# Causal mask added by VectorE while it takes each head's row extreme, in place of mask matmuls

### Which function is being tuned?

```python
q_lat = einsum('bqhd,hdl->bhql', q, k_eff)
attn = einsum('bhql,bkl->bhqk', q_lat, c_kv) / sqrt(hs)      # hs = 16, so a factor of 0.25
attn = where(tril(ones((T, T))), attn, -inf)                 # T = 164
attn = softmax(attn, axis=-1)
y_lat = einsum('bhqk,bkl->bhql', attn, c_kv)
```

### What does the change do?

VectorE's `tensor_tensor_reduce` adds the mask to a head's scores as it reads them from PSUM, writes the sum to SBUF and takes the row extreme of it: eight of them over 128 x 164 (a half of the round, four heads each) and four over 72 x 72 replace the four passes. The query weights are scaled by -0.25, so scores come out negated, the extreme is a minimum, the mask is 0 or 1e30, and the exponential is taken with scale -1 and the row minimum as bias per partition; so it becomes twelve instructions, one to a head and half. One semaphore per round becomes three counts (texts of element 0, texts of element 1, patches), both from VectorE to ScalarE and from ScalarE to TensorE. The mask matmuls go. Before the first round VectorE writes the negated mask to float32 tiles once.

```diff
@@ -718,19 +718,12 @@
             def score(n, p, g, b):
 
                 if b == 0:
-                    after(pe, s_shifted, n)
-                    for i in range(4):
-                        pe.matmul(ps[:, i, 0:2 * (STEP + NPATCH)].rearrange("p (g n) -> p g n", g=2)[:, :, 0:NTXT],
-                                  identb[:], maskb[:, 0:2 * NQ].rearrange("p (g n) -> p g n", g=2)[:, :, NPATCH:NQ],
-                                  start=True, stop=False, skip_group_check=True)
-                        pe.matmul(ps[0:PROWS, i, PP:PP + 128].rearrange("p (g n) -> p g n", g=2)[:, :, 0:NPATCH],
-                                  identb[:, 0:PROWS], maskp[:].rearrange("p (g n) -> p g n", g=2),
-                                  start=False, stop=False, skip_group_check=True)
+                    after(pe, s_masked, 3 * n)
                 keys = kT[p][g % 2]
                 for i in range(4):
                     r = slice(32 * i, 32 * i + 32)
                     pe.matmul(ps[:, i, STEP * b:STEP * b + NQ], qT[p][r, g // 2, b * SECOND:b * SECOND + NTXT],
-                              keys[r, g // 2, b * NQ:(b + 1) * NQ], start=False, stop=True, skip_group_check=True)
+                              keys[r, g // 2, b * NQ:(b + 1) * NQ], start=True, stop=True, skip_group_check=True)
                 if b == 1:
                     for i in range(4):
                         r = slice(32 * i, 32 * i + 32)
@@ -739,18 +732,21 @@
                             ps[0:PROWS, i, PP:PP + 128].rearrange("p (g n) -> p g n", g=2)[:, :, 0:NPATCH],
                             qT[p][r, g // 2, patches_of],
                             keys[r, g // 2, patches_of].rearrange("p (g n) -> p g n", g=2),
-                            start=False, stop=True, skip_group_check=True)
+                            start=True, stop=True, skip_group_check=True)
                     last.then_inc(s_scores, 1)
 
-            def turn_texts(b, rp):
-
+            def turn_texts(b, rp, n):
+
+                pe.wait_ge(s_probs, 3 * n - 2 + b)
                 for i in range(4):
                     last = pe.transpose(ps[:, 4 + b, i * NTXT:(i + 1) * NTXT],
                                         Pt[rp][:, i, b * (STEP + NPATCH):b * (STEP + NPATCH) + NTXT], ident[:])
                 last.then_inc(s_p_tr, 1)
 
-            def turn_patches(half, rp):
-
+            def turn_patches(half, rp, n):
+
+                if half == 0:
+                    pe.wait_ge(s_probs, 3 * n)
                 for m in range(2):
                     i = 2 * half + m
                     at = m * PTW
@@ -957,15 +953,12 @@
                 if k == 0:
                     pe.wait_ge(s_q_cp, j + 1)
                     pe.wait_ge(s_k0_cp, j + 1)
-                    if at == 0:
-                        pe.wait_ge(s_ld_mask, 32)
                 if k == 2:
                     pe.wait_ge(s_k1_cp, j + 1)
                 score(n, par, k, 0)
                 score(n, par, k, 1)
                 before_texts(j, k, par, at)
                 if not no_prev:
-                    pe.wait_ge(s_probs, n)
                     after(pe, s_yt, q)
                     if k == 0 and at > 1:
                         pe.wait_ge(s_xnT_cp, e + 1)
@@ -976,11 +969,11 @@
                             pe.wait_ge(s_ag_ev, e + 2)
                     if k == 2 and at:
                         pe.wait_ge(s_y_ev, 2 * c + 2)
-                    turn_texts(0, rp)
-                    turn_texts(1, rp)
+                    turn_texts(0, rp, n)
+                    turn_texts(1, rp, n)
                     before_patches(j, k, at)
-                    turn_patches(0, rp)
-                    turn_patches(1, rp)
+                    turn_patches(0, rp, n)
+                    turn_patches(1, rp, n)
                     weigh_values(q, prev_par, pg)
                 after_values(j, k, par, at)
 
@@ -1205,10 +1197,17 @@
                      ps[:, bank + 1, 0:D].rearrange("p (h d) -> p h d", d=HD)).then_inc(s_v_cp, 1)
 
             def probs(n, rp):
-                act.wait_ge(s_shifted, n + 1)
-                act.activation(two(Pt[rp], 0, STEP, NQ), two(Pt[rp], 0, STEP, NQ), ACT.Exp, scale=0.25)
-                act.activation(two(Pp[rp][0:PROWS], 0, 64, NPATCH), two(Pp[rp][0:PROWS], 0, 64, NPATCH), ACT.Exp,
-                               scale=0.25).then_inc(s_probs, 1)
+                for b in range(2):
+                    act.wait_ge(s_masked, 3 * n + b + 1)
+                    for i in range(4):
+                        r = Pt[rp][:, i, STEP * b:STEP * b + NQ]
+                        last = act.activation(r, r, ACT.Exp, scale=-1.0, bias=low[rp][:, b, i:i + 1])
+                    last.then_inc(s_probs, 1)
+                act.wait_ge(s_masked, 3 * n + 3)
+                for i in range(4):
+                    r = Pp[rp][0:PROWS, i, :].rearrange("p (g n) -> p g n", g=2)[:, :, 0:NPATCH]
+                    last = act.activation(r, r, ACT.Exp, scale=-1.0, bias=lowp[rp][:, i:i + 1])
+                last.then_inc(s_probs, 1)
 
             def pt_out(q, b):
                 act.wait_ge(s_p_tr, q + 1)
@@ -1245,8 +1244,8 @@
             embed_out(2)
             act.wait_ge(s_ld_prep, 16 * 7)
             for a in range(2):
-                copy(wuq.rearrange("p (a i r n) -> p a i r n", a=2, r=2, n=HD)[:, a],
-                     by_round(p_wuq)[:, a].rearrange("p r i n -> p i r n"))
+                act.activation(wuq.rearrange("p (a i r n) -> p a i r n", a=2, r=2, n=HD)[:, a],
+                               by_round(p_wuq)[:, a].rearrange("p r i n -> p i r n"), ACT.Copy, scale=-0.25)
             copy(identp[:, 0:NPATCH], ident[0:PROWS, NPATCH:PROWS])
             copy(identp[:, NPATCH:PROWS], ident[0:PROWS, 0:NPATCH]).then_inc(s_compact, 1)
             embed_out(3)
@@ -1480,18 +1480,23 @@
                     last = dve.tensor_scalar(kT[p][odd][:, 1, :], ps[:, 7, 0:TP], evens[:, odd:odd + 1], None, ALU.mult)
                 last.then_inc(s_k1_cp, 1)
 
-            def shift(n, rp):
+            def mask(n, rp):
 
                 dve.wait_ge(s_scores, n + 1)
-                st = two(ps[:, 0:4], 0, STEP, NQ)
-                sp_ = two(ps[0:PROWS, 0:4], PP, 64, NPATCH)
-                dve.tensor_reduce(mx[:], st, AX, ALU.max)
-                step(dve.tensor_reduce(mxp[:], sp_, mybir.AxisListType.XY, ALU.max))
-                dve.tensor_tensor(two(Pt[rp], 0, STEP, NQ), st, mx[:].unsqueeze(3).to_broadcast([128, 4, 2, NQ]),
-                                  ALU.subtract)
-                dve.tensor_tensor(two(Pp[rp][0:PROWS], 0, 64, NPATCH), sp_,
-                                  mxp[:].unsqueeze(2).unsqueeze(3).to_broadcast([PROWS, 4, 2, NPATCH]),
-                                  ALU.subtract).then_inc(s_shifted, 1)
+                dve.memset(carry[:, 0:1], 0.0)
+                for b in range(2):
+                    hidden = maskt[:, NPATCH:NPATCH + NQ] if b == 0 else maskt[:, 0:NQ]
+                    for i in range(4):
+                        at = slice(STEP * b, STEP * b + NQ)
+                        last = dve.tensor_tensor_reduce(Pt[rp][:, i, at], ps[:, i, at], hidden, 1.0, 3e38, ALU.add, ALU.min,
+                                                        low[rp][:, b, i:i + 1])
+                    last.then_inc(s_masked, 1)
+                for i in range(4):
+                    last = dve.tensor_tensor_reduce(
+                        Pp[rp][0:PROWS, i, :].rearrange("p (g n) -> p g n", g=2)[:, :, 0:NPATCH],
+                        ps[0:PROWS, i, PP:PP + 128].rearrange("p (g n) -> p g n", g=2)[:, :, 0:NPATCH],
+                        maskp[:].rearrange("p (g n) -> p g n", g=2), 1.0, 3e38, ALU.add, ALU.min, lowp[rp][:, i:i + 1])
+                last.then_inc(s_masked, 1)
 
             def y_over_sum(c, at, y, n, u0, u1):
 
@@ -1681,7 +1686,11 @@
                         xn_out(e, 4)
                 if k == 1 and at:
                     text_rows(c, 6)
-                shift(n, k % 2)
+                if at == 0 and k == 0:
+                    dve.wait_ge(s_ld_mask, 48)
+                    dve.tensor_scalar(maskt[:, NPATCH:NQ], maskb[:, NPATCH:NQ], -1.0, None, ALU.mult)
+                    step(dve.tensor_scalar(maskp[:], maskb2[:], -1.0, None, ALU.mult))
+                mask(n, k % 2)
                 if k == 0 and at > 1:
                     dve.wait_ge(s_ag_mm, e + 1)
                     find_slots(j - 3, 1 - par, 7, BESIDE)
```

More of the change, by code:

```diff
@@ L93, in early_fusion_program @@
         ident = sb("ident", [128, 128])
-        identb = sb("identb", [128, 128], BF16)
         maskb = sb("maskb", [128, 2 * NQ + 2 * NPATCH], BF16)
-        maskp = sb("maskp", [128, PROWS], BF16)
+        maskb2 = sb("maskb2", [PROWS, PROWS], BF16)
+        maskt = sb("maskt", [128, NPATCH + NQ])
+        maskp = sb("maskp", [PROWS, PROWS])
         gam = sb("gam", [128, D])
@@ L215, in early_fusion_program @@
         carry = sb("carry", [128, 2])
-        mx = sb("mx", [128, 4, 2])
```

(28 more changed lines are left out.)

### What does the profiler show before the change?

The page is one execution under the profiler, slowest core; times in us unless marked ns, Lnnn a source line. Parts: engine busy times, 40 slices in busy tenths (PEclk is TensorE's granted clock), DMA queues, the critical chain, the costliest instruction groups (busy, mean ns, idle before and its releaser), DMA issues.

```text
span 631.0 us, 15186 instructions
## 1 busy us (share of the span) xinstructions
PE 559.5 (89%) x4905; PEld 452.6 (72%) x4906; DVE 377.9 (60%) x1028; ACT 280.5 (44%) x682; POOL 189.2 (30%) x194
## 2 busy tenths in 40 slices
PE   6959998989889898998879999999999999994684
PEld 4646666756666666766758788999999999993553
DVE  7396786695968788686795753233333333333586
ACT  1226756465645556454531122444444444443331
POOL 6500405034424353333076550122222222221000
PEclk9989999999999999999988999999999999997799
DMA  8899999001000010100001161576777777773922
GB/s 258 236 336 350 348 350 336 22 3 47 2 23 23 0 45 1 47 2 33 15 1 47 58 244 42 181 210 212 206 208 225 212 210 204 212 222 104 281 77 86
DMA packets 67382, 90.16 MB, mean 143 GB/s; under 512 B 6000, under 2 KB 48464, under 8 KB 67216
## 3 DMA queue, kind: packets, MB, share of 16 engines
q1 hardware_dynamic: 61968, 75.54, 40.3%
q0 software_dynamic: 5376, 14.11, 6.4%
HBM read 51.40 MB, written 38.22 MB: 142 GB/s over the span
## 4 chain that ended last, share of the span: by engine, by line
PE 28%; issue 27%; DVE 19%; ACT 10%; POOL 9%; DMA 4%; SPq 2%; DVEq 0%; POOLq 0%
PE ps L657 7%; POOL eod L647 7%; ACT arena L1173 7%; PE ps L830 5%; DVE stats L1451 2%; PE ps L785 2%; PE ps L778 2%; PE ps L771 2%; ACT arena L1209 2%; PE ps L711 2%; DVE ysum L1502 1%; DMA arena<-in_uq_pad 1%; DMA h_all<-in_txt_w,ids 1%; DVE arena L1884 1%; PE ps L732 1%
## 5 line engine op out<-in xcount | busy, mean ns | idle before, releaser
L1173 ACT ACTIVATE arena<-ps 128x512 f32<-128x512 f32 (+4 forms) x312 | 138.1, 496 | 207.5 <-PE ps L748 44.6
L1098 PE MATMUL ps<-arena 128*128 128x128 f32 x768 | 93.8, 275 | 0.7 <-ACT arena L1173 0.7
L647 POOL DMA_INDIRECT eod<-arena,backi x48 | 46.6, 971 | 155.8 <-DVE arena L1814 155.8
L1107 PE MATMUL ps<-arena 128*128 x384 | 91.0, 379 | 0.0
L1098 PEld LDWEIGHTS ps<-arena 128*128 128x128 f32 x768 | 89.6, 192 | 1.1 <-ACT arena L1173 1.0
L1367 ACT ACTIVATE arena<-ps,eb1T 128x128 f32<-128x128 f32 x192 | 54.9, 368 | 70.3 <-PE ps L1098 70.3
L1814 DVE TENSOR_TENSOR arena<-ps,arena 128x256 f32<-128x256 f32 x48 | 20.4, 425 | 100.4 <-PE ps L1107 100.4
L1107 PEld LDWEIGHTS ps<-arena 128*128 128x128 f32 x384 | 69.1, 190 | 8.0
L589 POOL DMA_INDIRECT xg<-xrow,slots x48 | 47.1, 982 | 73.9 <-DVE slots L1573 61.2
L657 PE MATMUL ps<-arena 128*72 128x256 f32 (+5 forms) x240 | 61.7, 403 | 0.0
L830 PE MATMUL ps<-arena 128*128 128x256 f32 x256 | 61.0, 388 | 0.0
(11 more groups left out here) (200 smaller groups left out, 881.8 us busy)
## 6 DMA issues: line engine op xcount, KB each, us to landing
arena<-in_ew SPq DMA_DIRECT2D x56, 512.0 KB, 3.6
xg<-blank SPq DMA_DIRECT2D x21, 1088.0 KB, 12.9
arena<-xg SPq DMA_DIRECT2D x48, 136.0 KB, 3.0
arena<-eod SPq DMA_DIRECT2D x8, 512.0 KB
out<-arena SPq DMA_DIRECT2D x16, 128.0 KB
arena<-in_patches SPq DMA_DIRECT2D x3, 432.0 KB, 8.9
arena<-eod SPq DMA_DIRECT2D x8, 144.0 KB
arena<-in_eb SPq DMA_DIRECT2D x1, 1024.0 KB, 10.1
```

Of the source, the lines that this page charges most:

```text
L647: pool.indirect_dma_start(out=eod, out_offset=bass.IndirectOffsetOnAxis(ap=backi[:, t:t + 1], axis=0), in_=eo[t % 2], in_offset=None).then ...
L1098: last = pe.matmul(ps[:, 1 + p, m * 128:(m + 1) * 128], w1[p][:, k, m * 128:(m + 1) * 128], tokT[p][:, k, :], start=(k == 0), stop=(k == 1))
L1107: last = pe.matmul(ps[:, 4 + p, 0:D], hidT[p][:, k, :], w, start=(k == 0), stop=(k == 3))
L1173: return act.activation(o, i_, ACT.Copy)
```

### How long did it take before?

| | |
|---|---|
| median of three executions | 635.59 us |
| the profiled execution, its own time | 632.85 us |
| span of its records | 631.0 us |
| TensorE, VectorE, ScalarE, GpSimd busy | 559.5, 377.9, 280.5, 189.2 us |
| one pair in the middle, 200.32 to 236.01 us | 35.69 us; TensorE busy 31.75, VectorE 28.07, ScalarE 19.76; granted clock 1.00 |
| VectorE's passes in a round, L1488, L1489, L1490, L1492, mean | 1517, 444, 1525, 444 ns |
| ScalarE's exponentials in a round, L1209 and L1210, mean | 1298, 432 ns |
| ScalarE's gelu with a bias per partition, L1367, 128 columns, mean | 368 ns |

### What was expected?

TensorE, busy 31.75 of 35.69 us a pair, could save 21 us; half the rounds lose their saving in waits for ScalarE, and the key round is delayed: +1 us a pair, 8 over eight, 643 us, range 629 to 656.

### Did it help?

Slower: a run takes 3.9% more time than it did.

The changed kernel took 659.15 us (median; 658.64 to 659.52) against 635.17 us before: ratio 1.0393, interval 1.0358 to 1.0429. It is slower by 24 us. The forecast was 643 us in a range of 629 to 656, so the direction held and the size did not. All ratios here leave out executions over 1.5% above the fastest of their kernel; there is one, of 676.08 us, with the small exponentials alone.

What follows compares the result with a forecast made beforehand.

Steps and rivals of the forecast that it cites:

- TensorE loses eight mask matmuls, 0.67 us a round, and keeps only part of it: Each of 32 attention rounds: 21 us saved if TensorE alone set the pace, but about half the rounds lose it.
- VectorE keeps about its length, 3.7 to 4.6 us: VectorE per round: twelve mask instructions take 3.7 us overlapping well, 4.6 if not, against 3.8 for the four passes.
- ScalarE's exponentials take 1.5 to 1.9 us more a round: ScalarE per round: eight exponentials of 164 columns and four of 72 take 3.2 to 3.6 us with some overlap.
- The sum is +1 us a pair, 8 us over eight: Likely case over four-round pairs: lost savings and a key-round delay add 1 us a pair, 8 us in all, 643 us.
- two rounds that keep 0.67 us: In a pair of four rounds, about half keep the saving from the lost mask matmuls, 0.67 us each.
- one delay of 1.5 to 1.9: In the key round, the longer exponentials on ScalarE show as a delay; they take 1.5 to 1.9 us more a round.
- the lost saving of two rounds: About half of the rounds lose their 0.67 us mask-matmul saving in TensorE's waits for ScalarE.
- the queue: ScalarE works in order, so copies and the key eviction stand behind exponentials 1.5 to 1.9 us longer a round.
- The latent copy, the key eviction and the copies of the transposes stand behind the exponentials, and TensorE waits for them: ScalarE's in-order work in the rounds: about half of them lose their saving in such waits; the key round is delayed.

### Why the direction was right and the size wrong

The main cause of the slowdown: in a round, twelve exponentials with a bias per partition held ScalarE's queue for 3.56 us where two wide ones had held it for 1.54, and TensorE waited for what stood behind them, above all for the key eviction (ScalarE's copy of the next pair's keys out of PSUM; 3.13 us a pair against 0.86). With the exponentials alone made wide again in the changed kernel, it took 625.58 us; with them alone made small in the kernel before, 669.67 us. A pair below is the time from one start of the next pair's value matmuls to the next start.

- **TensorE loses eight mask matmuls, 0.67 us a round, and keeps only part of it.** Right. With wide exponentials and all the rest of the change the kernel was 1.1% faster than before. Its undisturbed pairs took 33.7 to 33.8 us against 35.5 us, so 1.7 us a pair of the possible 4 x 0.67 = 2.7 were kept. Of the rest 0.6 us is lost before router work of VectorE: TensorE waits 1.0 us a pair there in place of 0.4, with wide exponentials as with small ones.
- **VectorE keeps about its length, 3.7 to 4.6 us.** Too long. The eight and four mask instructions took 2.7 us (180.49 to 183.16 in the changed kernel's trace) against 3.8 before: 322 ns for 164 columns, and the read of the accumulator is hidden. It mattered little: between 60 and 300 us no wait of TensorE ended with the mask pass, and ScalarE stood idle for none of the exponentials.
- **ScalarE's exponentials take 1.5 to 1.9 us more a round.** Right, a little low: 3.56 - 1.54 = 2.0 us. About half of it, 1.1 us, is the bias. Without it each exponential of 164 columns took 332 ns in place of 422, and the kernel 635.97 us, the time of before; so cutting them up eats the gain of the lost matmuls, and the bias operand is the step from there to 659. The Trainium skill, ScalarE: Activation LUTs, What ACT_TABLE_LOAD costs, gives about 93 ns for each such operand; this case's 422 - 332 = 90 ns agree.
- **The sum is +1 us a pair, 8 us over eight.** This is the step that failed; a pair grew by 38.75 - 35.50 = 3.25 us. The forecast's own terms do not give +1 either: two rounds that keep 0.67 us and one delay of 1.5 to 1.9 make +0.2 to +0.6, and no term stands for the rest. Between the profiled executions the span grew by 26.1 us: 16.3 in the last five pairs of this kind, 9.6 in the two ahead of them (which also load and prepare), and the rest outside. Two terms of the sum were wrong.
  - The waits were sized too small. One pair has 2.3 us more before the value matmuls, 1.0 us before the query projection and 0.6 us more behind VectorE's router work: 3.9 us, where the forecast had one delay of 1.5 to 1.9 and the lost saving of two rounds, 1.3. Over that pair TensorE was idle 7.68 us in place of 3.83. The forecast had named the queue, and did not count what each of its waits would take.
  - A term was missing. Behind the last five of the 3.13 us waits TensorE's granted clock fell to half (0.50 where it had been 1.00), so the value matmuls over the text rows took 1.69 to 2.08 us in place of 1.13, and the transposes of probabilities behind them 1.51 to 1.97 in place of 1.09. The one pair of the five that began with the clock up took 37.31 us, the others 38.62 to 39.66. With eleven useless matmuls filling that wait, and ScalarE as loaded as in the changed kernel, the clock stayed up, a pair took 37.40 us and the kernel 653.64. So the clock cost some 1.3 to 2.4 us in a pair where it fell, and the forecast put it at nothing. The forecast worked with durations at full clock on both sides of a wait that it made longer itself.
- **The latent copy, the key eviction and the copies of the transposes stand behind the exponentials, and TensorE waits for them.** Right, and it is the place of about half of the cost: with the key eviction alone moved ahead of the exponentials the kernel took 646.87 us. In four of five pairs 2.8 of the 3.25 us came back (35.9 us a pair). What stayed stands mostly in the two pairs ahead of these (5.3 us) and in one pair in which VectorE stopped without a release (3.6 us), which no run explains.

What stays open: the exact share of the clock, 5 to 10 us of 24, and how much of the rest is each of the smaller waits. Why one wait of 3.14 us left the clock up and five of 3.13 did not is open too.

### What carries over to other kernels?

Before one wide ScalarE instruction is cut up so that each piece can carry its own bias, price the pieces with the operand (here eight of 422 and four of 344 ns against two instructions of 1298 and 432) and look at what stands behind them in the same queue: the price is paid by whoever waits for that. Where a change makes TensorE wait longer, look at the granted clock behind the wait, and do not carry the durations of full clock over. The mask pass on VectorE and the missing matmuls were a gain by themselves (1.1% with wide exponentials); the form of the exponential that they brought along spent it.

### What did the runs show of the hardware?

- An operand per partition made an exponential of 164 columns 90 ns longer (332 to 422) and one of 72 columns 93 ns (251 to 344).
- `tensor_tensor_reduce` with its accumulator read took 0.25 us from start to start at 164 columns and 0.15 us at 72, with sums and extremes in one pass from PSUM.
- In the changed kernel TensorE's clock fell after five of six waits of 3.13 to 3.14 us: the value matmuls behind them took 1.69 to 2.08 us in place of 1.13. With the small exponentials alone it fell after four of six waits of 2.56 to 2.57 us, and without the bias after four of seven of 1.67 to 2.02; in two cases of each it fell so late that only the matmuls and transposes behind the first value matmuls were slow (transposes 1.97 us in place of 1.09). So the wait's length alone does not tell whether the clock falls.
- Three kernels lost several us in one pair to a stop at its start that the profile puts down to no release: 2.88 us on VectorE with the wide exponentials and with the key eviction first, 3.75 us on TensorE with twenty useless matmuls. The kernel before and the changed one show no such stop at that place; its cause was not tried.
